# Attention scores from two 12-bit fp32 parts in two row halves of TensorE

**Profile.** One profiled execution on the slowest core, in us unless ns is written; L12 is line 12 of the kernel. 1 busy time (PEld: TensorE's weight loads), 2 busy tenths in 40 slices (PEclk: granted clock), 3 DMA queues, 4 the chain that ended last, 5 costly groups with the idle time before them and its releaser, 6 DMA issues. The chain is left out here.

```text
span 2221.9 us, 49869 instructions
## 1 busy us (share of the span) xinstructions
PE 2120.2 (95%) x20196; PEld 1109.0 (50%) x20196; DVE 1873.3 (84%) x3426; ACT 1330.1 (60%) x2512; POOL 737.7 (33%) x564
## 2 busy tenths in 40 slices
PE   6989999999999999999999999999999996999997
PEld 3524444454544444444444445444454543666675
DVE  6788888888888888888888888888888852899997
ACT  3406666666767666666767666666666774333332
POOL 5513333333333334333333333333333342121221
PEclk9958999999999999999999999999999998999999
DMA  5743432333333233323342343233332221111100
GB/s 163 196 119 94 136 97 87 96 103 97 99 97 96 87 97 96 96 87 96 111 119 89 112 117 97 87 97 97 96 92 89 80 82 39 36 43 41 42 24 17
DMA packets 271319, 202.59 MB, mean 91 GB/s; under 512 B 16625, under 2 KB 266354, under 8 KB 270962
## 3 DMA queue, kind: packets, MB, share of 16 engines
q1 hardware_dynamic: 269938, 195.21, 30.6%
q0 software_dynamic: 1152, 4.19, 0.6%
HBM read 109.41 MB, written 89.15 MB: 89 GB/s over the span
## 5 line engine op out<-in xcount | busy, mean ns | idle before, releaser
L1169 DVE TENSOR_REDUCE amax<-psA 128x1 f32<-128x512 f32 x2048 | 1283.9, 682 | 165.3 <-PE psA L886 155.2
L1121 ACT ACTIVATE probs<-psS 128x512 f32<-128x512 f32 x1792 | 940.2, 604 | 345.7 <-PE psC L904 222.8
L886 PE MATMUL psA<-keys,queries 96*128 96x512 bf16 x2048 | 739.9, 390 | 17.5 <-DVE amax L1169 15.9
L984 PE MATMUL psS<-queries,keys 102*128 102x512 bf16 (+7 forms) x2176 | 587.0, 342 | 1.3
L904 PE MATMUL psC<-probs,vals 128*32 128x512 f32 (+7 forms) x4352 | 463.5, 523 | 1.2 <-issue 1.1
L836 POOL TENSOR_TENSOR band_probs<-band_probs,side 128x2048 f32<-128x2048 f32 x64 | 288.6, 4528 | 284.5 <-PE psC L996 284.5
L886 PEld LDWEIGHTS psA<-keys,queries 96*128 96x128 bf16 x2048 | 192.9, 97 | 373.3 <-DVE amax L1169 200.7
L984 PEld LDWEIGHTS psS<-queries,keys 102*128 102x128 bf16 (+1 forms) x2176 | 204.4, 97 | 267.9 <-ACT probs L1121 101.6
L1116 ACT ACTIVATE band_probs<-psS 128x512 f32<-128x512 f32 x256 | 152.9, 597 | 103.4 <-PE psS L973 102.9
L904 PEld LDWEIGHTS psC<-probs,vals 128*32 128x32 f32 (+1 forms) x4352 | 100.0, 103 | 178.4 <-ACT probs L1121 106.4
L1495 PE MATMUL psG<-w_gate_up_T,f_xqT 128*128 128x352 f32 x512 | 162.1, 471 | 1.3 <-DVE f_silu L1663 0.8
(11 more groups left out here) (157 smaller groups left out, 1958.7 us busy)
## 6 DMA issues: line engine op xcount, KB each, us to landing
rel_skew<-rel_scores SPq DMA_DIRECT2D x32, 2048.0 KB, 6.9
rel_near<-rel_skew SPq DMA_DIRECT2D x64, 1024.0 KB, 7.1
keys<-k_ring SPq DMA_DIRECT2D x48, 256.0 KB, 5.7
queries<-q_parts SPq DMA_DIRECT2D x192, 64.0 KB, 2.3
q_parts<-parts SPq DMA_DIRECT2D x16, 384.0 KB, 3.0
k_ring<-parts SPq DMA_DIRECT2D x12, 384.0 KB, 3.2
x_tok<-in_L_attn_x POOLq DMA_DIRECT2D x8, 512.0 KB, 5.6
ctx_d<-ctx_turned SPq DMA_DIRECT2D x64, 64.0 KB, 2.3
```

What stands on the lines that cost most here:

```text
L886: t.matmul(small("M", m, n), qs[0:NR, qb, h, u * P:(u + 1) * P], keys[0:NR, par, h, c0:c0 + NQ], start=True, stop=True).then_inc(small_rea ...
L984: ins = t.matmul(bank[:, o:o + k], keys[0:nr, par, h, c0:c0 + P], qs[0:nr, qb, h, q0:q0 + k], start=True, stop=True, skip_group_check=True)
L1121: ins = a.activation(probs[:, probs_slot(it, n), half], src, ACT.Exp)
L1169: v.reduce_max(amax[:, pair, k:k + 1], small("M", m, n), AX.X).then_inc(small_taken, 1)
```

**Starting point.**

- median of 2 runs: 2223.19 us (2222.4 to 2223.98)
- span of the profiled execution: 2221.9 us
- PE busy: 2120.2 us (95%)
- PE weight loads busy: 1109.0 us (50%)
- DVE busy: 1873.3 us (84%)
- ACT busy: 1330.1 us (60%)
- POOL busy: 737.7 us (33%)
- mean granted TensorE clock: 0.979

**Task.**

```python
B, S, D, H, R = 2, 2048, 256, 16, 64            # head size 16
def attention(x, W_qkv, b_qkv, W_out, b_out, rel_emb_k, rel_emb_v):
    dist = clip(idx[None, :] - idx[:, None], -R, R) + R
    pe_k, pe_v = rel_emb_k[dist], rel_emb_v[dist]
    q, k, v = split_heads(x @ W_qkv + b_qkv)
    q = q / sqrt(16)
    score = einsum('bhqd,bhkd->bhqk', q, k) + einsum('bhqd,qkd->bhqk', q, pe_k)
    attn = softmax(score)
    ctx = einsum('bhqk,bhkd->bhqd', attn, v) + einsum('bhqk,qkd->bhqd', attn, pe_v)
    return merge_heads(ctx) @ W_out + b_out
x = x + attention(layernorm(x), ...)
x = x + ffn(layernorm(x), ...)   # SiLU-gated, 704 wide, fp4 quantize-dequantize in blocks of 16
```

**Patch.** Queries and keys become two fp32 parts. The upper part comes from scaling by 1 + 2^-12 and clearing the lowest 12 bits of the pattern (ScalarE scales, VectorE clears), the lower part is the difference (VectorE). Three products of parts are kept: 48 rows a head, and 2 or 4 more for the shift, in two parts as well. The operands are read by TensorE as float32r. Heads 0 and 2 of a group lie on partitions from 0, heads 1 and 3 on partitions from 64. Each letter M or S of ORDER now stands for two products, of two heads in different halves and for the same queries and keys, issued next to each other; the strings are rewritten for that. A new letter K clears the low bits of the shift on VectorE, and GpSimd keeps one subtraction of its four operations on the shift. The arrays of parts have the same bytes in on-chip memory and 4/3 of the bytes in the projections' buffer and DRAM.

```diff
...
+F32, F32R, I32 = mybir.dt.float32, mybir.dt.float32r, mybir.dt.int32
...
-PART_Q = (0, 0, 1, 0, 2, 1)
-PART_K = (0, 1, 0, 2, 0, 1)
+PART_Q = (0, 0, 1)
+PART_K = (0, 1, 0)
 NR = len(PART_Q) * HD
-NRL, NRH = NR + 3, NR + 6
+SPLIT_UP, SPLIT_BITS = 1.0 + 2.0 ** -12, -4096
+NRL, NRH = NR + 2, NR + 4
...
+        parts = sb("parts", [P, BANKS, 2, NQ])
...
-            def third(n, bank):
-                wait_alone(pool, passed, p2_ready, n * BANKS + bank + 1)
-                g.tensor_sub(parts[:, bank, 2, :], res[:, bank, :], parts[:, bank, 1, :]).then_inc(p3_ready, 1)
...
-                a.activation(parts[:, bank, 0, :], psP[:, bank, :], ACT.Identity, bias=bias[:, bank:bank + 1]).then_inc(p1_ready, 1)
-            def second(n, bank):
-                act.wait_ge(res_ready, n * BANKS + bank + 1)
-                a.copy(parts[:, bank, 1, :], res[:, bank, :]).then_inc(p2_ready, 1)
...
+                a.activation(res[:, bank, :], psP[:, bank, :], ACT.Identity, bias=bias_up[:, bank:bank + 1],
+                             scale=SPLIT_UP).then_inc(p1_ready, 1)
...
-                    dve.wait_ge(p3_ready, (n - 1) * BANKS + bank + 1)
-                v.scalar_tensor_tensor(res[:, bank, :], psP[:, bank, :], bias[:, bank:bank + 1], parts[:, bank, 0, :],
+                    dve.wait_ge(set_out[bank], stores_of(bank, n))
+                v.tensor_scalar(parts[:, bank, 0, :].bitcast(I32), res[:, bank, :].bitcast(I32), SPLIT_BITS, None,
+                                ALU.bitwise_and).then_inc(hi_ready, 1)
+                dve.wait_ge(hi_ready, n * BANKS + bank + 1)
+                v.scalar_tensor_tensor(parts[:, bank, 1, :], psP[:, bank, :], bias[:, bank:bank + 1], parts[:, bank, 0, :],
                                        ALU.add, ALU.subtract).then_inc(res_ready, 1)
...
-        self.q_parts = d("q_parts", [3, B * D, S], BF16)
-        self.k_ring = d("k_ring", [3, B * D, S], BF16)
+        self.q_parts = d("q_parts", [2, B * D, S])
+        self.k_ring = d("k_ring", [2, B * D, S])
...
-        self.rel_rows = sb("rel_rows", [NR, P], BF16)
+        self.rel_rows = sb("rel_rows", [HALF + NR, P])
...
-    "VMCSRDMSMMSMRMSM", "SMMSMSMMS", "SBMMSSMS", "SVMMSMSSM",
-    "SMVMRMSMSRMMVMSM", "SSMSSM", "SMMVMSMXSMS", "SSMMVVMMSMS",
-    "SMSSMSV", "SMMSSSMX", "SMSMVVSMMSM", "SSSXVMXSM",
-    "SMSSSM", "SVSSMSM", "SMVMSSSMTM", "SMSPVMSMMSMVF",
+    "VMCSRDMSMR", "SMSM", "SBMSM", "SVMSM",
+    "SMVRMSRMVM", "SSM", "SMVMXSM", "SMVVSM",
+    "SMSV", "SMSMX", "SMVVSM", "SXVMXS",
+    "SMS", "SVMS", "SMVSTM", "SPVMKSMMVF",
...
-RATE = tuple(x.count("M") for x in ORDER)
+RATE = tuple(2 * x.count("M") for x in ORDER)
...
+def product_of(n):
+    pair, rest = divmod(n, 2 * CH * APER)
+    u, rest = divmod(rest, 2 * APER)
+    k, half = divmod(rest, 2)
+    return 2 * pair + half, u, k
+def rows_from(h, n):
+    return slice(h % 2 * HALF, h % 2 * HALF + n)
+def place_of(h):
+    return h % 2 * (HG // 2) + h // 2
...
-        keys, qs, vals, keys_in, q_in = io.keys, io.qs, io.vals, io.keys_in, io.q_in
+        qs_raw, vals, keys_in, q_in = io.qs, io.vals, io.keys_in, io.q_in
+        keys, qs, rel_rows = io.keys[:].bitcast(F32R), io.qs[:].bitcast(F32R), c.rel_rows[:].bitcast(F32R)
...
-                for r, (cut, count) in enumerate(((m_pool, 3 * m + 1), (m_pool, 3 * m + 3), (shift_ready, m + 1))):
-                    wait_alone(sp, passed, cut, count)
-                    sp.dma_start(qs[NR + r:NRH:3, qb], shift[:, r, :]).then_inc(shift_in[qb], 16)
+                for r, cut in enumerate((shift_cut, shift_ready)):
+                    wait_alone(sp, passed, cut, m + 1)
+                    for half in range(2):
+                        r0 = HALF * half
+                        sp.dma_start(qs_raw[r0 + NR + r:r0 + NRH:2, qb], shift[APAIRS * half:APAIRS * (half + 1), r, :]).then_inc(shift_in[qb], 16)
...
-                wait_alone(pool, passed, unit_done, emptied("T", m))
-                p = nc.gpsimd
-                p.tensor_copy(shift[:, 0, :], sres[:, 0, :]).then_inc(m_pool, 1)
-                wait_alone(pool, passed, m_pool, m * 3 + 1)
-                p.tensor_sub(sres[:, 1, :], sres[:, 0, :], shift[:, 0, :]).then_inc(m_pool, 1)
-                wait_alone(pool, passed, m_pool, m * 3 + 2)
-                p.tensor_copy(shift[:, 1, :], sres[:, 1, :]).then_inc(m_pool, 1)
-                wait_alone(pool, passed, m_pool, m * 3 + 3)
-                p.tensor_sub(shift[:, 2, :], sres[:, 1, :], shift[:, 1, :]).then_inc(shift_ready, 1)
+                wait_alone(pool, passed, shift_cut, m + 1)
+                nc.gpsimd.tensor_sub(shift[:, 1, :], sres[:], shift[:, 0, :]).then_inc(shift_ready, 1)
...
-                t.matmul(small("M", m, n), qs[0:NR, qb, h, u * P:(u + 1) * P], keys[0:NR, par, h, c0:c0 + NQ],
+                r = rows_from(h, NR)
+                t.matmul(small("M", m, n), qs[r, qb, h // 2, u * P:(u + 1) * P], keys[r, par, h // 2, c0:c0 + NQ],
                          start=True, stop=True).then_inc(small_ready, 1)
...
-                    ins = t.matmul(score("R", m, k)[:, u * P:(u + 1) * P], qs[0:NR, qb, k, u * P:(u + 1) * P], c.rel_rows[:],
+                    ins = t.matmul(score("R", m, k)[:, u * P:(u + 1) * P], qs[r, qb, k // 2, u * P:(u + 1) * P], rel_rows[r],
...
-                        c0, nr = ring_col(tile), NRL if e else rows_of(tile)
-                        ins = t.matmul(bank[:, u * P:(u + 1) * P], keys[0:nr, par, h, c0:c0 + P], qs[0:nr, qb, h, u * P:(u + 1) * P],
+                        c0, r = ring_col(tile), rows_from(h, NRL if e else rows_of(tile))
+                        ins = t.matmul(bank[:, u * P:(u + 1) * P], keys[r, par, h // 2, c0:c0 + P], qs[r, qb, h // 2, u * P:(u + 1) * P],
...
-                        c0, nr = ring_col(tile), rows_of(tile)
-                        ins = t.matmul(bank[:, o:o + k], keys[0:nr, par, h, c0:c0 + P],
-                                       qs[0:nr, qb, h, q0:q0 + k], start=True, stop=True, skip_group_check=True)
+                        c0, r = ring_col(tile), rows_from(h, rows_of(tile))
+                        ins = t.matmul(bank[:, o:o + k], keys[r, par, h // 2, c0:c0 + P],
+                                       qs[r, qb, h // 2, q0:q0 + k], start=True, stop=True, skip_group_check=True)
...
-                            some(1)
+                            some(2)
                         elif kind == "S":
-                            part(2 * step + half // 2, half % 2)
-                            half += 1
+                            for _ in range(2):
+                                part(2 * step + half // 2, half % 2)
+                                half += 1
...
-                pair, k = divmod(n, APER)
-                v.reduce_max(amax[:, pair, k:k + 1], small("M", m, n), AX.X).then_inc(small_taken, 1)
+                h, u, k = product_of(n)
+                v.reduce_max(amax[:, place_of(h) * CH + u, k:k + 1], small("M", m, n), AX.X).then_inc(small_taken, 1)
...
+            def cut_high(m):
+                dve.wait_ge(unit_done, emptied("T", m))
+                if m:
+                    dve.wait_ge(shift_in[(m - 1) % QB], ((m - 1) // QB + 1) * 4 * 16)
+                v.tensor_scalar(shift[:, 0, :].bitcast(I32), sres[:].bitcast(I32), SPLIT_BITS, None,
+                                ALU.bitwise_and).then_inc(shift_cut, 1)
...
-        self.keys = ctx.enter_context(nc.sbuf_tensor("keys", [NRH, 2, HG, S], BF16))
-        self.qs = ctx.enter_context(nc.sbuf_tensor("queries", [NRH, QB, HG, NQ], BF16))
+        self.keys = ctx.enter_context(nc.sbuf_tensor("keys", [HALF + NRH, 2, HG // 2, S], F32))
+        self.qs = ctx.enter_context(nc.sbuf_tensor("queries", [HALF + NRH, QB, HG // 2, NQ], F32))
...
-    def load_keys(self, sp, dr, g, par, rows):
-        for r in rows:
-            p = PART_K[r]
-            sp.dma_start(self.keys[16 * r:16 * r + 16, par], dr.k_ring[p, g * HG * HD:(g + 1) * HG * HD, :]
-                         .rearrange("(h d) c -> d h c", h=HG)).then_inc(self.keys_in, 16)
...
+    def load_keys(self, sp, dr, g, par, pieces):
+        for i in pieces:
+            half, r = divmod(i, len(PART_K))
+            r0 = HALF * half + 16 * r
+            sp.dma_start(self.keys[r0:r0 + 16, par], heads_of(dr.k_ring[PART_K[r], g * HG * HD:(g + 1) * HG * HD, :], half)).then_inc(self.keys_in, 16)
     def load_queries(self, sp, dr, g, qb):
-        for r, p in enumerate(PART_Q):
-            sp.dma_start(self.qs[16 * r:16 * r + 16, qb], dr.q_parts[p, g * HG * HD:(g + 1) * HG * HD, qb * NQ:(qb + 1) * NQ]
-                         .rearrange("(h d) c -> d h c", h=HG)).then_inc(self.q_in[qb], 16)
+        for half in range(2):
+            for r, p in enumerate(PART_Q):
+                r0 = HALF * half + 16 * r
+                sp.dma_start(self.qs[r0:r0 + 16, qb],
+                             heads_of(dr.q_parts[p, g * HG * HD:(g + 1) * HG * HD, qb * NQ:(qb + 1) * NQ], half)).then_inc(self.q_in[qb], 16)
+def heads_of(rows, half):
```

(100 more changed lines are left out.)

10 lines of the change are left out of this document (2 added, 8 removed).

**Outcome.** Run time went up by 15.9%.

The changed kernel takes 2577.69 us (2564.4 to 2590.98, 2 runs) against 2223.19 us: ratio 1.1586, 95% interval 1.1439 to 1.1732, so about 355 us slower. The profiled execution has a span of 2589.3 us, 367 us more than that of before.

What follows compares the result with a forecast made beforehand. TensorE was taken to bound attention, with VectorE's idle time of about 220 us limiting the gain; half of that back, 105 us, and nothing from the projections gave 2223 - 105 = 2118 us, range 2,055 to 2,205.

Steps and rivals of the forecast that it cites:

- 130 to 235 us less: Attention: TensorE's net loss of work, about 300 us saved on score products against 65 to 170 us added by 128-column products.
- TensorE bounds the stage, VectorE is next: Attention: in a stretch of 200 us TensorE is busy 196.56 us, VectorE 173.35 and ScalarE 137.43.
- The new product streams as bf16 does, and two halves overlap: Attention's 512-column score products: a pair in two row halves takes an estimated 0.28 us instead of 0.44 us.
- That saves about 300 us of TensorE: Attention: about 1,920 pairs of 512-column products, some 845 us before, cost TensorE about 300 us less.
- The near and relative products of 128 columns add 65 to 170 us: Attention: 1024 near and 512 relative products go from about 0.10 us to 0.14 to 0.21 us each through wider loads.
- Maxima in pairs over three banks hold the engines more tightly, but half of VectorE's idle time comes back: Attention: of VectorE's idle time, about 220 us, half is saved, 105 us, despite tighter holding between the two engines.
- The projections trade passes: nothing: Projections stage: a ScalarE and a GpSimd pass are traded for a VectorE pass, with no change in time.
- The rival that was named: Attention: new products take all full fp32 passes, a perfect pair 0.85 against 0.44 us, ending near 3,000 us; slower given 0.14.
- the 141 ns that had been assumed from the transposes: Attention's score pairs: each of a pair's two weight loads takes 141 ns, as the transposes' fp32 load does.

**Why the prediction was wrong.**

The prediction was 2,118 us and a faster kernel; measured were 2,577.69 against 2,223.19 us. The main cause: where the next product in TensorE's queue waits, those behind it wait as well, and the changed kernel makes TensorE stand until VectorE or ScalarE gives back a PSUM bank, 11.1 us of a 64.3 us iteration, where it was 1.7 of 53.1 us. Over 31 iterations the difference is about 290 us (230 us by the narrowest way of counting). Taking each maximum over 128 of its 512 columns, which shortens it from 684 to 287 ns, gave 208 us back to the changed kernel and only 32 us to the kernel before, so VectorE's part is shown by a run; ScalarE's is read from the waits in the traces alone. The second cause is the work of 128 columns, 3.7 us an iteration or 115 us. A third, smaller one is the clock, at most 84 us, part of which lies within the other sums. Against them stands a saving of about 100 us on the products of 512 columns, where 300 us had been forecast; so even without the time in which it stood TensorE had about 15 us more to do, not 130 to 235 us less.

- **"TensorE bounds the stage, VectorE is next."** Right for the kernel before: TensorE stood 1.7 of 53.1 us an iteration, and VectorE was busy 87% of a stretch of 200 us.
- **"The new product streams as bf16 does, and two halves overlap."** Right as a mechanism. Two products of 512 columns start 3 ns apart. Of 246 cases between 600 and 1,800 us in which one unbroken pair stands right behind another, the second started 0.23 to 0.24 us after the first in 94 and 0.33 to 0.35 us after it in 142 (the first pair behind other work or a wait); the mean is 0.30 us, where I had estimated 0.28 us. The Trainium skill, "TensorE: Matmul & The Clock Gate", section "Measured speedup vs the span model", counts about 4 ns of issue for each further product in a tile of its own; the trace agrees with its 3 ns.
- **"That saves about 300 us of TensorE."** Mis-sized. Without the time in which it stood, the maxima and score products went from 27.1 to 23.9 us an iteration, 3.2 us or about 100 us in all. The estimate took every pair to be unbroken. Between 600 and 1,800 us of the trace, of 489 maxima pairs with nothing between their two products 262 started over 0.26 us apart, where the second one waits for a bank of its own; an unbroken maxima pair took 330 ns until the next matmul. A first product behind a wait also takes 0.50 us until its result is out, before 0.39 us.
- **"The near and relative products of 128 columns add 65 to 170 us."** Right in size: they went from 2.7 to 5.2 us an iteration, about 78 us. The price was misread all the same: I had put one at 0.10 us, from its busy time, where in the kernel before one followed the other every 55 ns, and 0.058 us more for each lies within the 0.04 to 0.11 us that I had added. The transposes, which the prediction left out, took another 1.2 us an iteration or 37 us, as the first near product behind them starts 0.20 instead of 0.11 us after the last transpose. Together the work of 128 columns went from 6.2 to 9.9 us an iteration, 115 us. It is the operands: with bf16 parts in the new order it stayed 6.2, with the fp32 parts in the old order it was 9.8. The near products follow each other every 113 ns, before 55 ns, and a load takes 188 ns instead of 97 ns. The views of that line, before and after (duration in ns: least, median, most):

```profile
L973 PEld LDWEIGHTS psS<-queries,keys x1024: 95/97/152, 176.5 to 1822.5; 99*128 99x128 bf16 x160, 102*128 102x128 bf16 x11
```

```profile
L984 PEld LDWEIGHTS psS<-queries,keys x1024: 182/188/335, 183.2 to 2182.6; 50*128 50x128 f32 x160, 52*128 52x128 f32 x11
```

  The Trainium skill, "TensorE: Matmul & The Clock Gate", section "Weight-path perf modes — Fast Weight Load (FWL) and DoubleRow", has Fast Weight Load, a quicker way of reading the weights, on for 128 weights of a type other than FP32; the two durations agree with it.
- **"Maxima in pairs over three banks hold the engines more tightly, but half of VectorE's idle time comes back."** This is the step that failed, with the wrong sign. VectorE's idle time ahead of the maxima grew from 165.3 to 491.5 us. A saving on TensorE reaches the end only if it can go on to the next product, and what stands next in the queue needs a bank that VectorE frees every 0.68 us at best or ScalarE every 0.60 us. In front of the value products TensorE stands because the banks are full; behind 0.9 to 1.9 us of value products VectorE has emptied them and waits. The operands and the pairs each bring it about: with the old products in the new pairs and order the kernel took 2366.76 us, 141 us more than before, and TensorE stood 4.8 us an iteration; with the new products singly in the old order it took 2385.32 us, 160 us more, and stood 5.3 us, probably because it comes to the banks sooner. Together it is 11.1 us. A bank moved from the scores to the maxima changed nothing (2575.9 us): loads of maxima products waited 250 us less for VectorE and loads of scores 227 us more for ScalarE. The Trainium skill says as much of packed arrays: "Tiling speeds up TensorE but not PSUM evacuation" ("TensorEngine Tiling (Array Packing)", section "PSUM Bottleneck"); the trace agrees, with maxima of 682 ns before and 684 ns after the change and exponentials of 604 ns in both.
- **"The projections trade passes: nothing."** Nearly: the first maximum of attention starts at 132.7 instead of 127.4 us.
- **Not in the prediction: the clock.** In the 31 iterations TensorE's granted clock was at the lower of its levels, 1.2 GHz, for 167 us, in the same part of the kernel before for none. At most half of that, 84 us, can be lost to it. The two runs of the changed kernel, 2564.4 and 2590.98 us, had mean granted clocks of 0.955 and 0.941. It shows best in the value products, which took 15.4 instead of 13.7 us an iteration: 3.6 us of the 15.4 ran at the lower level, and half of that is the size of the whole difference. With the shortened maxima it was 44 us, so up to 61 of the 208 us that came back there are the clock's. It was 14 us with the old products in the new pairs and order and 34 us with the new products singly in the old order, so the 54 us by which the change costs more than these two together (355 against 141 and 160) can be the clock's too. Kernels in which TensorE stood longer had more of it, with one exception: 0, 14, 34, 44, 169 and 167 us where it stood 1.3 to 1.7, 4.8, 5.3, 6.7, 10.2 and 11.1 us an iteration, but 352 us where it stood 8.6. What brings the lower level is not shown.
- **The rival that was named**, a product taking all the passes of full fp32, 0.85 us for 512 columns, and the time ending near 3,000 us, did not happen, and its price was misread. The eight value products in 1.07 us are two groups of four that run side by side, each with 512 columns, and the second group starts 0.43 us after the first. Full fp32 products of 512 columns follow each other just as fast in the projections before, 16 in 7.03 us:

```profile
70.10 7.03 PE L459 MATMUL psP<-xnT,w_qkv_sb 128*128 128x512 f32 x16
```

  So an overlapped pair in full fp32 would have taken about 0.43 us, no more than the two bf16 products that it replaces (0.44 us), against the 0.23 us that the new pairs reach.

Open: the runs don't show what the changed kernel would take with neither VectorE nor ScalarE in the way, nor whether another order of the same products would keep the overlap. With the scores in pairs and the maxima products single and spread out it took 2671.78 us, but its clock was at the lower level for 352 instead of 167 us, and half of that difference, 92 us, is about all by which it is slower than the change. So that run says nothing sure about the order.

**What to carry to other kernels.**

When one engine is full and feeds others through a few PSUM banks, a faster product is worth what the readers of the banks let through, not its own difference: put the pace of the readers (here 0.68 and 0.60 us a bank) beside the new pace of the writer before counting a saving. Issuing products in pairs doubles the step of the ring: it needs two free banks at one moment, and here it turned waits that were hidden into stops of the queue (1.7 to 4.8 us an iteration from pairs and order alone, with the old products). Where weights are loaded for only 128 columns of work, the four-byte format cost by its load here (a product every 113 instead of 55 ns), however fast its columns stream.

**What was not expected of the hardware.**

The reduced fp32 product in 64 rows streamed 512 columns in about the time of bf16 (a pair 0.23 us behind another within a run, before 0.22 us for one product). Its weight load of 128 columns took 188 to 192 ns with 48 to 52 rows, while the fp32 load of the transposes with 128 rows took 143 ns; so the load was not the 141 ns that had been assumed from the transposes. The kernel before already had the better row, the fp32 loads of the projections with 190 ns (least, median, most):

```profile
L459 PEld LDWEIGHTS psP<-xnT,w_qkv_sb x128: 190/190/337, 16.2 to 111.1; 128*128 128x128 f32 x128
```

Products of different row halves don't always start in the order of the program. Here the queue holds four near products of one half (L984) and then a maxima pair (L896), whose first product is in the other half. That first product starts beside the first near product and ahead of the other three; the second one of the pair, in the half of the near products, starts behind them:

```profile
649.85 0.32 PE L984 MATMUL psS<-queries,keys 50*128 50x128 f32 x1
649.87 0.50 PE L896 MATMUL psA<-keys,queries 48*128 48x512 f32 x1
650.02 0.49 PE L984 MATMUL psS<-queries,keys 50*128 50x128 f32 x3
650.35 0.45 PE L896 MATMUL psA<-keys,queries 48*128 48x512 f32 x1
```

Of the 601 maxima pairs between 600 and 1,800 us, 112 have other products between their two starts, all but one of them pieces of 128 or 384 columns.
